# Layer 0 of a two-layer network: another begin, another order of queries, masks and joins, sign weights

### What is the reference?

```python
x = L0_attn_x                                   # (32, 256, 128) f32
xn = _layernorm(x, axis=-1)
x = x + _L0_attn_ref(xn, ...) + _L0_ffn_ref(xn, ...)
xn = _layernorm(x, axis=-1)
x = x + _L1_attn_ref(xn, ...) + _L1_ffn_ref(xn, ...)   # S4D convolution, 8 experts

def _L0_attn_ref(x, Wq, Wk, Wv, Wo):            # 16 heads, 4 key/value heads of 64
    q, k, v = x @ Wq.T, x @ Wk.T, x @ Wv.T      # split into heads
    q, k = rope(q), rope(k)                     # x * cos + swapped halves * sin
    # chunked linear attention: (q k^T * decay mask) v, no softmax
    return out @ Wo.T

def _L0_ffn_ref(x, w1, b1, w2, b2):             # 128 -> 512 -> 128
    # bw = alpha * sign(w), alpha = mean |w| of a row
    return gelu(x @ bw1.T + b1) @ bw2.T + b2
```

### What does the change do?

Setup: the decay masks, x of batches 4 to 31 and the taps are loaded from ScalarE's queue, not SyncE's; the first feed-forward weights are kept as signs, and their scale goes into the Gelu. Begin of layer 0: moments and norm of batch 0 come ahead of the weight split and the taps. Pipeline: the first layer has two matmuls per product; queries of the next batch are projected ahead of the values of quarter 1; each of the five items has its own `rot`; the join of the next batch's first queries stands between the two masks of the last quarter; each bank of scores waits for its own mask.

```diff
+    sp.dma_start(w["x1"][:, 0:TILES // 8, :], ...).then_inc(w["s_x_first"], 16)   # setup, SyncE
...
+    act.wait_ge(s_exp, 2)                                                        # setup, ScalarE
+    act.dma_start(w["decay"], d["decay"]).then_inc(w["s_decay"], 16)
+    for q in range(1, 8):
+        a = q * TILES // 8
+        act.dma_start(w["x1"][:, a:a + TILES // 8, :], xr[:, a:a + TILES // 8, :]).then_inc(w["s_x"], 16)
+    for dst, src in w["tap_loads"]:
+        act.dma_start(dst, src).then_inc(w["s_taps"], 16)
     act.wait_ge(s_areal, 1)
...
-    nc.scalar.activation(w["bw1T"], pt[0][:], ACT.Copy).then_inc(s_cp, 1)
+    nc.scalar.activation(w["sign1T"][:], pt[0][:], ACT.Copy).then_inc(s_cp, 1)
...
-        rot = [sb(f"head_turned{i}", [P, 2, S]) for i in range(2)]
+        rot = [sb(f"head_turned{i}", [P, 2, S]) for i in range(ITEMS)]
...
                     norm(0, b + 2, ve1, pw1, rs1)                                # GpSimd
+                if isinstance(b, int) and b == -1:
+                    prepare_taps()
...
-                reach(pe, mask_ready, 2 * n)                                     # scores, TensorE
                 for j in range(2):
+                    reach(pe, mask_ready, 2 * n - 1 + j)
...
-                    last = product(bank[:, c * S:(c + 1) * S], bw1h[:, rows], bw1l[:, rows], xnTh[par][:], xnTl[par][:])
+                    out = bank[:, c * S:(c + 1) * S]
+                    t.matmul(out, sign1T[:, rows], xnTh[par][:], start=True, stop=False)
+                    last = t.matmul(out, sign1T[:, rows], xnTl[par][:], start=False, stop=True)
...
                 if cur:                                                          # body, TensorE
                     scores(b, 2, par)
-                    values(n + 1, 1, vv[par])
                 if nxt:
                     queries(b + 1, 0, nb)
                 if cur:
+                    values(n + 1, 1, vv[par])
...
-                reach(act, item_ready, item - 1)                                 # copy_item, ScalarE
+                reach(act, cos_done, item - 1)
+                reach(act, turned[k - 2], landed(b if k > 1 else b - 1))
...
                 if nxt:                                                          # body, VectorE
                     moments(0, b + 1, x_there, ((rs1, b + 1), (agg1, b + 1)), st1, b + 2, agg1)
+                if isinstance(b, int) and b == -1:
+                    split_weights()
...
-                    mask(b, 3)
+                    mask(b, 3, pairs=(0,))
                 if nxt:
-                    join(q_item(b + 1, 0), slot_of(nb, 1), qs[0], landed(b + 1, nb, 1))
+                    join(q_item(b + 1, 0), b + 1, 1, qs[0])
+                if cur:
+                    mask(b, 3, pairs=(1,))
+                if nxt:
                     cosine(q_item(b + 1, 1), slot_of(nb, 2), qs[1])
```

More of the change, by code:

```diff
@@ L44 @@
 QUARTERS = 4
+ITEMS = 1 + QUARTERS
 EPS_LN, EPS_RMS = 1e-5, 1e-6
@@ L98, in layer0_loads @@
     wv = flat[0][:, at:at + NKV * HD]
-    at += NKV * HD
-    w["bw1T"] = flat[0][:, at:at + HID]
     w["wtap"] = flat[1][:, 0:TAPS * CH].rearrange("p (k h) -> p k h", k=TAPS)
@@ L116, in layer0_loads @@
     w["s_weights"], w["s_x"] = (ctx.enter_context(nc.semaphore(n)) for n in ("s_weights", "s_x_loaded"))
+    w["s_x_first"], w["s_decay"] = (ctx.enter_context(nc.semaphore(n)) for n in ("s_x_first_loaded", "s_decay_loaded"))
+    w["decay"] = decay[:]
     w["s_taps"] = ctx.enter_context(nc.semaphore("s_tap_loads"))
@@ L122, in layer0_loads @@
              (rope_c[:], d["rope_c"]), (rope_s[:], d["rope_s"]),
-             (decay[:], d["decay"]), (b1[:], d["ffn_b1"]),
+             (b1[:], d["ffn_b1"]),
              (b2[:], d["ffn_b2"].partition_broadcast(P)),
@@ L140, in setup_block @@
         ta, tb = sb("sign_pos", [P, HID]), sb("sign_neg", [P, HID])
-        alpha = sb("alpha", [P, HB + 1])
+        alpha = w["alpha"]
         bw = sb("bw_rows", [P, 2, HID])
@@ L170, in _ @@
                 sp.dma_start(dst, src).then_inc(s_in, 16)
[L172 to L180, removed]
+            sp.dma_start(w["x1"][:, 0:TILES // 8, :], xr[:, 0:TILES // 8, :]).then_inc(w["s_x_first"], 16)
+            for dst, src in w["layer0_loads"]:
+                sp.dma_start(dst, src).then_inc(w["s_weights"], 16)
         @block.tensor
@@ L196, in _ @@
             nc.scalar.activation(s4[:, 0, :], lar[:].rearrange("p c n -> p (c n)"), ACT.Exp).then_inc(s_exp, 1)
+            xr = d["x"].rearrange("b (t p) d -> p (b t) d", p=P)
+            act.wait_ge(s_exp, 2)
[5 more added lines that the diff above has]
+                act.dma_start(dst, src).then_inc(w["s_taps"], 16)
             act.wait_ge(s_areal, 1)
@@ L222, in _ @@
                 step(v.tensor_scalar(tb[:], src, 0.0, None, ALU.is_lt))
[L223 to L228, removed]
+                if m == 0:
+                    v.tensor_tensor(bw[:, m, :], ta[:], tb[:], ALU.subtract).then_inc(s_bw, 1)
+                else:
+                    step(v.tensor_tensor(ta[:], ta[:], tb[:], ALU.subtract))
+                    step(v.scalar_tensor_tensor(tb[:], ta[:], alpha[:, HB:HB + 1], src, ALU.mult, ALU.subtract))
+                    v.tensor_tensor(bw[:, m, :], tb[:], src, ALU.add).then_inc(s_bw, 1)
                 dve.wait_ge(s_bw, m + 1)
@@ L295, in layer0_block @@
         wq, wqh, wql, wk, wkh, wkl, wv, wvh, wvl, wo, rope_c, rope_s, decay, b1, b2, gate, rmsw, ident, flip, rownum = w["layer0"]
-        bw1h, bw1l = w["bw1h"], w["bw1l"]
+        sign1T, alpha = w["sign1T"], w["alpha"]
         loads, s_w, s_x = w["layer0_loads"], w["s_weights"], w["s_x"]
@@ L327, in layer0_block @@
         item_done, item_copied = sem("item_done"), sem("item_copied")
-        turned = [sem(f"item_turned{i}") for i in range(2)]
+        turned = [sem(f"item_turned{i}") for i in range(ITEMS)]
         cos_done, sin_done, item_ready = sem("item_cos_done"), sem("item_sin_done"), sem("item_ready")
@@ L353, in q_item, with landed @@
             return 5 * b + 1 + u
+        def landed(b):
+            return 64 * b + 64
         def slot_of(par, k):
@@ L382, in clear, with turn @@
                 sp.dma_start(slots[bass.ds(first, count)].rearrange("m p d -> p m d"), zero[:, 0:count, :]).then_inc(s_zeroed, 16)
-            def turn(item, at):
+            def turn(item, k, at):
                 sp.wait_ge(item_copied, item + 1)
                 for to, start in ((0, 32), (32, 0), (64, 96), (96, 64)):
-                    sp.dma_start(rot[at][to:to + 32], raw[at][start:start + 32]).then_inc(turned[at], 16)
+                    sp.dma_start(rot[k][to:to + 32], raw[at][start:start + 32]).then_inc(turned[k], 16)
             def body(b, par, cur, prev, nxt, old):
@@ L391, in body @@
                 if cur:
-                    turn(q_item(b, 2), slot_of(par, 3))
-                    turn(q_item(b, 3), slot_of(par, 4))
+                    turn(q_item(b, 2), 3, slot_of(par, 3))
+                    turn(q_item(b, 3), 4, slot_of(par, 4))
                 if nxt:
-                    turn(k_item(b + 1), slot_of(nb, 0))
-                    turn(q_item(b + 1, 0), slot_of(nb, 1))
-                    turn(q_item(b + 1, 1), slot_of(nb, 2))
+                    turn(k_item(b + 1), 0, slot_of(nb, 0))
+                    turn(q_item(b + 1, 0), 1, slot_of(nb, 1))
+                    turn(q_item(b + 1, 1), 2, slot_of(nb, 2))
                 if not prev:
@@ L429, in _, with prepare_taps @@
             g.tensor_copy(hrows[:, :, D:D + 1], rownum[:].unsqueeze(2)).then_inc(s_rows, 1)
[L431 to L442, removed]
+            def prepare_taps():
+                pool.wait_ge(w["s_taps"], 16 * len(w["tap_loads"]))
+                tap = Chain(pool, s_tap)
+                wtap, win, cb, pick = w["wtap"], w["win"], w["conv_b"], w["pick"]
+                for k in range(TAPS):
+                    tap(g.tensor_tensor(wtap[:, k, :], win, wtap[:, k, :], ALU.mult))
+                tap(g.tensor_copy(w["taps"][:, 0], wtap))
+                tap(g.tensor_tensor(w["taps"][:, 1], wtap, w["taps"][:, 0].bitcast(F32), ALU.subtract))
+                tap(g.tensor_copy(w["bias"][:], cb[:]))
+                tap(g.tensor_tensor(low_b[:], cb[:], w["bias"][:].bitcast(F32), ALU.subtract))
+                tap(g.tensor_scalar(low_b[:], low_b[:], pick[:, 1:2], None, ALU.mult))
+                tap(g.tensor_scalar(cb[:], w["bias"][:].bitcast(F32), pick[:, 0:1], None, ALU.mult))
+                tap(g.tensor_tensor(w["bias"][:], cb[:], low_b[:], ALU.add))
             def norm(n, number, counted, powered, ready):
@@ L623, in _, with copy_item @@
             act.wait_ge(s_w, 16 * len(loads))
-            def copy_item(item, at):
+            def copy_item(item, b, k, at):
                 act.wait_ge(item_done, item + 1)
-                reach(act, item_ready, item - 1)
+                reach(act, cos_done, item - 1)
+                reach(act, turned[k - 2], landed(b if k > 1 else b - 1))
```

(60 more changed lines are left out.)

### What does the profiler show before the change?

The page is one execution under the profiler, slowest core; times in us unless marked ns, Lnnn a source line. Parts: engine busy times, 40 slices in busy tenths (PEclk is TensorE's granted clock), DMA queues, the critical chain, the costliest instruction groups (busy, mean ns, idle before and its releaser), DMA issues. The chain is left out here.

```text
span 1621.3 us, 39869 instructions
## 1 busy us (share of the span) xinstructions
PE 1464.4 (90%) x12452; PEld 1282.6 (79%) x12453; DVE 1008.3 (62%) x2288; ACT 635.3 (39%) x1413; POOL 469.7 (29%) x708
## 2 busy tenths in 40 slices
PE   0699999999999999999996999766699999999898
PEld 0588888888888888888885788644599999999787
DVE  5488787887878878788783489322244444444355
ACT  1244344443444434444342223211244444444365
POOL 2112121222212222122121067672133333333332
PEclk9999999999999999999998899899799999999999
DMA  8123332323323233232332433999611111111176
GB/s 258 41 71 78 89 91 73 88 75 88 92 73 88 75 88 91 74 88 75 88 91 80 142 113 118 314 361 303 182 49 47 48 47 46 49 46 49 36 240 177
DMA packets 180979, 175.13 MB, mean 108 GB/s; under 512 B 25687, under 2 KB 155482, under 8 KB 180698
## 3 DMA queue, kind: packets, MB, share of 16 engines
q1 hardware_dynamic: 156474, 142.80, 31.0%
q0 software_dynamic: 8448, 17.58, 3.0%
q10 hardware_dynamic: 16016, 14.23, 2.8%
HBM read 84.45 MB, written 48.12 MB: 82 GB/s over the span
## 5 line engine op out<-in xcount | busy, mean ns | idle before, releaser
L737 DVE TENSOR_TENSOR probs<-bank_s,decay 128x768 f32<-128x768 f32 x256 | 233.0, 951 | 7.2 <-PE bank_s L509 6.5
L509 PE MATMUL bank_s<-q_roped,k_roped 64*128 64x256 f32 (+1 forms) x2048 | 204.8, 340 | 14.5 <-DVE q_roped L751 14.5
L1359 POOL DMA_INDIRECT scratch_shares<-slot_result,slot_home x136 | 130.2, 957 | 297.4 <-DVE slot_home L1335 292.5
L509 PEld LDWEIGHTS bank_s<-q_roped,k_roped 64*128 64x128 f32 x2048 | 168.8, 189 | 46.3 <-issue 21.5
L521 PE MATMUL bank_av<-probs,v_rows 128*64 128x256 f32 (+1 forms) x2048 | 195.8, 334 | 0.2 <-ACT attn_outT L632 0.2
L632 ACT ACTIVATE attn_outT<-bank_av 128x512 f32<-128x512 f32 x128 | 76.7, 599 | 253.4 <-PE bank_av L521 253.4
L521 PEld LDWEIGHTS bank_av<-probs,v_rows 128*64 128x64 f32 x2048 | 127.6, 137 | 53.2 <-issue 1.4
L1338 DVE TENSOR_TENSOR slot_rowsT_low<-bank_rowsT,slot_rowsT_high 128x128 fp32r<-128x128 f32 x136 | 39.7, 292 | 208.8 <-ACT slot_rowsT_high L1314 208.8
L1310 ACT ACTIVATE silu_a<-bank_a 128x448 f32<-128x448 f32 x136 | 74.0, 544 | 220.9 <-PE bank_g L1267 220.9
L628 ACT ACTIVATE head_rows<-bank_q 128x512 f32<-128x512 f32 x160 | 95.7, 598 | 161.3 <-PE bank_q L488 139.1
L446 POOL TENSOR_SCALAR ln_var_eps<-ln_mean_var 128x2 f32<-128x2 f32 x64 | 14.3, 223 | 483.2 <-issue 269.2
(11 more groups left out here) (267 smaller groups left out, 3277.1 us busy)
## 6 DMA issues: line engine op xcount, KB each, us to landing
head_turned<-head_rows SPq DMA_DIRECT2D x640, 64.0 KB, 2.0
toeplitz<-scratch_kpad SPq DMA_DIRECT2D x24, 1024.0 KB, 10.8
scratch_slot_in<-zero_rows SPq DMA_DIRECT2D x34, 264.0 KB, 2.8
slot_rows<-scratch_slot_in SPq DMA_DIRECT2D x136, 66.0 KB, 1.8
taps_then_toeplitz<-scratch_kpad SPq DMA_DIRECT2D x8, 1024.0 KB, 11.2
expert_shares<-scratch_shares SPq DMA_DIRECT2D x32, 256.0 KB, 4.1
x<-in_x SPq DMA_DIRECT2D x8, 512.0 KB, 7.3
scratch_x2T<-x2T SPq DMA_DIRECT2D x32, 128.0 KB, 1.8
```

Of the source, the lines that this page charges most:

```text
L509: last = t.matmul(bank_s[j][:, h, c * S:c * S + S - c * P], kf[par][r, u // 2, c * P:(c + 1) * P], qs[u][r, j, c * P:S], start=True, stop= ...
L737: v.tensor_tensor(pp[u % 2][:, j], bank_s[j][:, :, 0:SCW], decay[:, 2 * u + j], ALU.mult).then_inc(mask_ready, 1)
L1359: g.indirect_dma_start(d["shares"], bass.IndirectOffsetOnAxis(ap=home[at][:, 0:1], axis=0), orow[ring][:], None).then_inc(stored[ring], 16)
```

### How long did it take before?

| | |
|---|---|
| median of 3 runs | 1625.38 us |
| profiled execution | 1623.25 us, its span 1621.3 us |
| granted TensorE clock, 100 to 840 us | 1.00 of full |
| busy in those 740 us | TensorE 729.02, VectorE 589.25, ScalarE 324.41, GpSimd 156.87 us |
| third matmul of the first layer, `bank_m<-xnT_high,bw1T_low` | 128, busy 35.8 us |

### What was predicted before the run?

The prediction took layer 0 to be bound by TensorE. Its terms, 15 us for the dropped matmul, 8 for the scores' waits and 9 for the start, sum to 32 us, giving 1593 us, range 1580 to 1606.

### Faster or slower?

New time over old: 0.9814, so faster.

The changed kernel takes 1594.22 us (median of 4 runs, 1593.33 to 1595.42), against 1625.69 us before: ratio 0.9814, 95% interval 0.9800 to 0.9827. The two medians differ by 31.5 us, and the ratio stands for 30. The profiled executions took 1595.42 and 1623.25 us, spans 1593.6 and 1621.3 us, 27.7 apart; between 90 and 830 us the granted clock is 1.00 as before.

What follows compares the result with a forecast made beforehand.

Steps and rivals of the forecast that it cites:

- The third matmul: First feed-forward layer: dropping the third matmul of each product, 128 in all at 0.115 us between starts, saves 15 us, not 36.
- The waits of the scores for roped queries: Scores wait 31 times, 11.7 us; joining next queries earlier, projecting them earlier and the split bank wait save 8 us.
- The way to the other side: Join between the last two masks holds the scores 1.5 us in 31 batches, 46 us, giving 1648 us; slower 0.03.
- The begin: Before TensorE's first transpose: moments and norm first, against bulk loads on ScalarE; net 6 to 15 us, taken as 9.
- some 9 us less: Start: with moments and norm first, TensorE waits only for VectorE's weight preparation, which loses one of four parts.
- 3 us more: Setup: bulk loads issued by ScalarE delay its sines and copies, so setup ends about 3 us later.
- TensorE was to wait for VectorE's weight preparation: Start: with moments and norm first, that preparation alone holds the first transpose; part of some 9 us less.
- the dropped part: Start: VectorE's weight preparation loses one of its four parts; included in the some 9 us less.

### Why was the prediction right, and where its steps were off?

The main cause: layer 0 is bound by TensorE's order, and the change took work and waits out of that order and let it begin earlier. The medians fell by 31.5 us (1625.69 to 1594.22 us), the profiled executions by 27.8. Of the profiled pair's gain, 8.8 us lie ahead of TensorE's first transpose (47.57 to 38.78 us) and 19.8 between it and the last transposes of layer 0; layer 1 gave back 0.9. The forecast was 1593 us from three terms: 15 us for a dropped matmul, 8 for waits of the scores, 9 for the begin.

- **The third matmul, 15 us: right.** Priced by the distance of two starts, 0.115 us, and not by the 0.28 us of its record. With a third matmul put back in each product the kernel took 1607.81 us, 14 us more by the medians and 15 by the ratio, and a batch 25.13 us, not 24.64. The 36 us that the records add up to were never there.
- **The waits of the scores for roped queries (queries after the rotary embedding), 8 us: 7 net, from two terms that the prediction didn't part.** The wait fell from 11.7 us to 2.5. From the last projection of a batch's values to the next scores it was 0.62 us before (413.31 to 413.93) and is 0.20 (421.59 to 421.79). Against that 0.42 us a batch stands 0.2 us for the values that now part the queries from the first layer: two more borders of 0.21 instead of 0.12 us. That cost was in no term; that the net still came near 8 is luck in part. Per batch, 0.47 for the matmuls + 0.42 - 0.20 gives 0.69 us, which is what a batch lost (25.34 to 24.65 us), and 31 batches 21 us, beside the 19.8 measured. Some of the rest lies at the start of the pipeline: the first batches still took 25.4 to 25.9 us, and TensorE's last three waits for roped queries stand there.
- **What removes the waits: the prediction named the join, the earlier projection and the split bank wait together; the earlier projection does it.** With the join of the next queries behind both masks of the last quarter again the kernel took 1598.07 us, and a batch 24.68 us, hardly more than the 24.64 of the changed kernel; with the projection put back as well, 1606.07 us and a wait of 19.3 us. With two buffers for the swapped halves in place of five, and the join between the masks, the waits returned too (11.9 us, and 11.7 for the logits). The split bank wait wasn't tried by itself; where the waits returned it was in place. In the changed kernel the second of the masks ended at 421.70 us and the next scores began at 421.79, so a wait for both masks would have ended in time there, if only by 0.09 us; that is read from the trace, not tried.
- **The way to the other side, a join between the masks that waits for its halves and holds the mask, 46 us: real, kept off by the other parts, and priced too high.** With the earlier projection alone undone, VectorE waited 23.9 us for the halves between the two masks, and the kernel took 1616.15 us. With the join behind both masks as well it took 1606.07 us. So the held mask costs 10 us, about 0.3 us a batch with 0.8 us of waiting, where the forecast had 1.5; the other 12 of these 22 us are the late queries themselves. With two buffers for the halves as the only part put back VectorE waited 27.0 us and the kernel took 1626.96 us, no better than before the change; the share of the held mask in those 33 us is open. In the changed kernel VectorE's waits for halves add up to 4.7 us.
- **The begin, 6 to 15 and taken as 9: measured 8.8, but not by the sum that was given.** Its terms were some 9 us less and 3 us more, which make 6; why 9 was taken it didn't say. The 3 us came as foreseen: ScalarE was held by the issues of the bulk loads until 30.63 us, and layer 0's first instruction came at 33.77 us, not 30.65. Against them stood 11.9 us and not 9: from that first instruction to the first transpose it was 16.9 us and is 5.0. The tap preparation moved off the norm's way; with it put back the first transpose ran at 50.31 us and the kernel took 1607.24 us. One step was wrong: TensorE was to wait for VectorE's weight preparation, but that ended at 37.75 us, and the transpose came 1.0 us later, behind the norm (shift at 37.66, normalised rows from 37.76 to 38.64). The preparation took 3.1 us (34.63 to 37.75), where 7.5 less the dropped part would have been 5.8. So the 9 was right in part by luck.

### What carries over to other kernels?

Price a removed instruction on the binding engine by the distance to the next start, not by its record. When an operation is moved ahead of a mask that TensorE needs, find the whole way of its inputs first, copy, DMA and buffer: VectorE took its instructions in order here, so its wait for the halves reached the mask and the logits behind it. Where the parts of a change lean on each other, undo them together as well as singly: putting back the order of the queries alone cost 22 us, putting back the place of the join with it only 12, so the single price of a part holds only beside the others. The join between the masks gained some 4 us, hardly clear of noise, and cost 10 when its input came late.

### What did the runs show of the hardware that was not expected?

TensorE pays at the border between the projections and the f32 score and value products: starts 0.21 or 0.22 us apart where neighbours of one kind are 0.12 us apart. So the order of equal work costs 0.2 us a batch here, about 6 us in all. With the values ahead of the queries again the stretch around them took 4.81 us in place of 5.01. Whether the number type or the shape of the tile makes the price wasn't parted.

The low part of the key weights, `wk_low`, is a subtraction of two tensors on VectorE; in the changed kernel, and with the tap preparation put first again:

```profile
35.72 0.41 DVE L742 TENSOR_TENSOR wk_low<-attn_outT,wk_high 128x256 fp32r<-128x256 f32 x1
...
36.58 0.94 DVE L742 TENSOR_TENSOR wk_low<-attn_outT,wk_high 128x256 fp32r<-128x256 f32 x1
```

It took 0.41 us while GpSimd worked on the norm's few columns, and 0.93 us (before) and 0.94 us (with the taps put first) while GpSimd multiplied taps; `wq_low` took 1.21 against 1.74 us in both. So moving the taps also shortened VectorE's preparation, from 6.0 us (34.96 to 40.97, taps first) to 3.1. The Trainium skill, page "SBUF — State Buffer", section "Who interferes with whom", says that a VectorE instruction with two SBUF inputs contends with a GpSimd instruction that reads SBUF. The trace agrees: 0.41 against 0.94 us for the same subtraction. These two runs differ in the place of the taps alone, so GpSimd's work is the cause; that it acts through this contention is not parted from other ways. The cast `wq_high`, with one input, was slowed as well, 1.20 against 0.67 us, and that sentence doesn't cover it.
